# 32 destinations instead of 64 per edge group, gather indices copied on chip, and one-hots built a step earlier in a graph network kernel

## The chip, the core and the metric

The kernel runs on one core of a Trainium2 chip. The core has five engines, each with its own instruction stream: TensorE (PE in the rows, with its weight loads as PEld), VectorE (DVE), ScalarE (ACT), GpSimd (POOL) and SyncE (SP). They meet at semaphores only. DMA transfers are issued by SP and by POOL and run beside the engines. The metric is the device time of one execution in microseconds (us).

## What is computed

There are 6250 nodes with 128 features and 206250 edges (100000 in both directions and one loop per node), sorted by destination. Two layers follow each other; the change touches the first, and there the two places at which edges are worked on.

```python
row, col = edge_index                      # source and destination of each edge
ef  = relu(concat(x[row], x[col]) @ ei_w1 + ei_b1) @ ei_w2 + ei_b2
ew  = sigmoid(ef @ ew_w + ew_b)[:, 0]      # one weight per edge
out1 = layernorm(gelu(gcn(x, W1, b1, row, col, ew)))
ef  = layernorm(ef + relu(concat(out1[row], out1[col], ef) @ eu_w1 + eu_b1) @ eu_w2 + eu_b2)
ew  = sigmoid(ef @ ew_w + ew_b)[:, 0]
out2 = layernorm(gelu(gcn(out1, W2, b2, row, col, ew)))
# gcn: xw = x @ W; deg = segment_sum(ew, col) + 1; dinv = rsqrt(deg)
#      segment_sum(dinv[row] * ew * dinv[col] * xw[row], col) + dinv**2 * xw + b
```

The second layer averages the rows of each node's sources, multiplies by a weight and normalises. It has a stage of its own at the end of the program, which the change leaves alone.

## The kernel before

Everything is float32 unless a tile is named below as something else. The edges, padded to 206848, are cut into 404 groups of 512 (`GE`); a group is 4 rows of 128 edges (`SUB`), and 4 groups (`U`) make a step, so each edge stage has 101 steps (`STEPS`). Since the edges are sorted, the destinations of a group lie close together: a group starts at a base and its destinations are looked for in a window of `WIN` = 64 nodes from there. Were a group wider than the window, the whole stage would run again for the next window (`rounds`, worked out on the chip from the widest group).

**Start (L378 to L457).** SP loads the destinations as 101 rows of 2048 (`gdst_i`, L380), DVE takes each group's base off, SP stores the result (`rel_d`, L382) and the bases, loads the sources, and at the end loads two arrays in the order in which later stages want them, 128 partitions with runs of four elements (`srct`, L391, and `rel`, L395). Each of these waits for the one before it.

**Edge stage, run twice (`edge_round`).** The first run makes the first weights `ew`, the second (`update`) the second ones. POOL gathers the sources' rows out of a table with an indirect DMA per row of 128 edges, 16 in a step (`gather_rows`, L602). The four groups of a step have a slot each in `rows_gat`; POOL waits until a slot's rows of the step before were used (`free`) and stored (`s_keep`). The indices it reads lie in `idx`, two halves of two groups. SP fills a half with a DMA from `src_pad` (`load_indices`, L577) as soon as the gathers that read it have landed, and just ahead of it stores the two groups' feature rows (`keep_rows`, L586) for the sum stage. Then SP loads, for each group, the group's relative destinations broadcast to 64 partitions (L631) and the 64 window rows of the destination table (L634). From these a one-hot matrix of 64 window rows by 512 edges is made, by ScalarE in the first run (Square and Relu, L873 and L877) and by DVE in the second (L654); PE multiplies it with the window rows (L834, or L782 and L795). DVE also builds a 64 wide one-hot per row of edges (L712) with which PE adds up the weighted degrees (L820), `pd[2, 64] += wts.T @ hot`, four products a group.

**Sum stage, run twice (`sum_kept_round`).** For each step: ScalarE makes a one-hot of each edge's source (`one_hots`, L1001 and L1005, one pair for each half of the step), PE looks up `dinv` with it (`look`, L1045, two blocks of 24 products), DVE picks one entry per edge out of the looked-up rows (`pick`, L1099, 16 a step), weighs it (L1107), multiplies it into the 32 wide window one-hots (`hot_of`, L1113, into `hotw`), and makes the next window one-hots (L1090, bfloat16). PE adds up the kept rows with `hotw` as the stationary operand (`sums`, L1058), ScalarE copies the partial sums out (`stage_parts`, L1011), PE folds them (`fold_windows`, L1067), ScalarE copies again (`stage_folded`, L1016) and POOL adds the result into `acc` (L1136). SP feeds the stage with the kept rows (L980) and a broadcast of part of the source number (L974).

The order on each engine is written out by hand. In step `it` the two that matter are

```python
# PE
look(it + 1, 1 - par); sums(it, par, k); fold_windows(it - 1, 1 - par)
# ScalarE
stage_parts(it - 1, 1 - par); one_hots(it + 1, 1 - par, k + par); stage_folded(it - 1, 1 - par)
```

Names in the rows are those of the memory that a tile is cut from: `counts` holds `rows_gat`, `rows_kept`, `srcp_row` and `hotp`, `pieces` holds the one-hots, `hotw`, `parts` and, in the kernel after, `idx_all`; `pt`, `pu`, `pz` and `pd` are pairs of PSUM banks.

## Time and profile before

| | |
|---|---|
| median of the runs shown | 8200.31 us (3 runs, 8194.02 to 8200.82) |
| the profiled execution, its span | 8205.21 us, 8203.5 us |
| busy in the span | PE 66%, DVE 53%, POOL 43%, ACT 37% |
| TensorE clock granted, mean | 0.749 of full speed |
| moved by DMA | 1080.99 MB, 1162592 packets |

The shares are means over stages that differ: in the page's 40 slices POOL is at 7 tenths in slices 4 to 13 and 20 to 29, which are the two edge stages, and at 1 in slices 14 to 18 and 30 to 34, the two sum stages. So the profile is read stage by stage. A matmul's end is modelled and matmuls overlap, so the busy time of a line of PE can be longer than the time it holds the engine; where it matters, starts are compared.

### The profile page before, as it was taken

What the parts mean: (1) busy time and instruction counts of PE and PEld (TensorE: products, weight loads), DVE (VectorE), ACT (ScalarE), POOL (GpSimd) and SP (SyncE); (2) the same over time, 40 slices, a digit from 0 to 9 for tenths busy, and PEclk for the clock granted to TensorE, in tenths of its full rate; (3) what the DMA queues carried; (4) which work ended last, traced back from release to release, by engine and by line L of the source; (5) the groups of instructions that cost most, each with busy time, mean ns of one, the idle gap of its engine ahead of it and who ended that gap; (6) DMA issues with size and microseconds to landing.
All of it is one profiled execution on the core that took longest, in us unless ns stands there. A gap on an engine that the chain in (4) does not pass through costs nothing. (4 is left out here: it accounts for less than half of the span.)

```text
span 8203.5 us, 197125 instructions
## 1 busy us (share of the span) xinstructions
PE 5425.2 (66%) x47611; PEld 4266.1 (52%) x47611; DVE 4312.5 (53%) x19425; ACT 3051.7 (37%) x5286; POOL 3540.6 (43%) x4859
## 2 busy tenths in 40 slices
PE   0025545555454666647999999999766662899981
PEld 0024444444444555535666666666555552688861
DVE  1134444444444666653555555555566667888852
ACT  0013333333333344423444444444344441566640
POOL 0027777777775111105777777777411110122210
PEclk9955555555555555558999999999865555999985
DMA  0536666666664554516777777777554550000000
GB/s 35 20 103 158 158 157 160 161 159 161 159 159 113 155 153 153 153 54 168 210 212 211 210 211 209 212 211 211 136 159 154 154 153 34 13 0 0 0 16 16
DMA packets 1162592, 1080.99 MB, mean 132 GB/s; under 512 B 383996, under 2 KB 928001, under 8 KB 1161578
## 3 DMA queue, kind: packets, MB, share of 16 engines
q1 hardware_dynamic: 1007392, 656.42, 28.6%
q0 software_dynamic: 155136, 423.83, 20.6%
q8 instruction: 27, 0.44, 0.0%
q14 instruction: 37, 0.30, 0.0%
HBM read 837.53 MB, written 243.87 MB: 132 GB/s over the span
## 5 line engine op out<-in xcount | busy, mean ns | idle before, releaser
L602 POOL DMA_INDIRECT counts<-tab_p,idx x1616 | 1539.0, 952 | 1059.7 <-DMA idx<-src_pad 572.2
L602 POOL DMA_INDIRECT counts<-tab_pr,idx x1616 | 1613.1, 998 | 707.8 <-issue 449.0
L834 PE MATMUL pz<-win,pieces 64*128 64x64 f32 x3232 | 697.4, 388 | 866.9 <-DVE zl L681 720.6
L834 PEld LDWEIGHTS pz<-win,pieces 64*128 64x128 f32 x3232 | 642.1, 294 | 923.8 <-issue 921.6
L1136 POOL TENSOR_TENSOR acc<-acc,pieces 128x32 f32 x808 | 198.4, 246 | 1685.0 <-issue 1581.5
L873 ACT ACTIVATE pieces<-pieces,iota_col 64x512 f32<-64x512 f32 x404 | 288.0, 713 | 1238.1 <-DMA win<-tab_q 1238.1
L820 PE MATMUL pd<-pieces,wts 128*2 128x64 f32 x6464 | 555.3, 264 | 232.3 <-DVE acc L726 215.4
L1216 PE MATMUL pz<-counts,pieces 128*128 128x286 bf16 x4557 | 682.9, 285 | 0.1
L820 PEld LDWEIGHTS pd<-pieces,wts 128*2 128x2 f32 x6464 | 508.9, 105 | 333.4 <-DVE acc L726 314.5
L1099 DVE SCALAR_TENSOR_TENSOR pieces<-iota_t,srct,pt 128x98 f32<-128x98 f32 x1616 | 400.1, 314 | 497.8 <-PE pt L1045 497.8
L666 DVE BATCH_NORM_STATS2 st<-pz 128x6 f32<-128x64 f32 x1616 | 252.7, 219 | 767.8 <-PE pz L806 590.0
L806 PE MATMUL pz<-wv,pieces 128*128 128x65 f32 x3232 | 626.0, 276 | 0.0
L1280 POOL TENSOR_TENSOR acc<-acc,staged_sums 128x11 f32 x806 | 187.6, 233 | 974.2 <-issue 857.1
L904 ACT ACTIVATE pieces<-pu,eub 128x512 f32<-128x512 f32 x404 | 277.6, 687 | 887.3 <-PE pu L795 887.3
L805 PE MATMUL pz<-wz,pieces 128*128 128x65 f32 x3232 | 604.9, 269 | 0.8 <-ACT pieces L904 0.8
L712 DVE TENSOR_SCALAR pieces<-iota_row,rel 128x64 f32<-128x64 f32 x3232 | 604.6, 275 | 0.9
L1045 PE MATMUL pt<-counts 64*128 64x98 bf16 x4848 | 236.4, 279 | 527.8 <-ACT counts L1005 527.8
L1191 DVE TENSOR_SCALAR pieces<-cell_ids,tmpb 128x540 bf16<-128x540 f16 x1612 | 572.1, 355 | 0.0
L681 DVE TENSOR_REDUCE zl<-pieces 128x4 f32<-128x256 f32 x404 | 169.7, 420 | 750.5 <-ACT wts L893 740.0
L1216 PEld LDWEIGHTS pz<-counts,pieces 128*128 128x128 bf16 x4557 | 441.4, 97 | 102.2 <-issue 0.8
L805 PEld LDWEIGHTS pz<-wz,pieces 128*128 128x128 f32 x3232 | 491.8, 192 | 1.6 <-ACT pieces L904 1.6
L806 PEld LDWEIGHTS pz<-wv,pieces 128*128 128x128 f32 x3232 | 492.5, 193 | 0.0
(273 smaller groups left out, 10510.0 us busy)
## 6 DMA issues: line engine op xcount, KB each, us to landing
kept_d<-counts SPq DMA_DIRECT2D x808, 256.0 KB
counts<-kept_d SPq DMA_DIRECT2D x808, 256.0 KB
pieces<-rel_d SPq DMA_DIRECT2D x808, 128.0 KB
counts<-srcp_d SPq DMA_DIRECT2D x808, 64.0 KB
counts<-tab_p,idx POOLq DMA_INDIRECT x1616, 3.8
counts<-tab_pr,idx POOLq DMA_INDIRECT x1616, 4.0
win<-tab_qs SPq DMA_DIRECT2D x404, 48.0 KB
idx<-src_pad SPq DMA_DIRECT2D x404, 4.0 KB
```

The costliest lines, as they stand in the source:

```text
L602: pool.indirect_dma_start(out=rows_gat[:, u, j, 0:width], out_offset=None, in_=table, in_offset=bass.IndirectOffsetOnAxis(ap=idx[:, u // 2 ...
L666: nc.vector.bn_stats(st16[:, u * SUB + j, :], z[:, j, 0:ED])
L712: last = nc.vector.tensor_scalar(hot[:, u, j, :], iota_row[:, :], rel[:, ds(i * SUB + j, 1)], None, ALU.is_equal)
L805: nc.tensor.matmul(o, tT[:, u, j * P:(j + 1) * P], wz[:, :], start=True, stop=False)
L806: last = nc.tensor.matmul(o, uT[:, u % 2, j * P:(j + 1) * P], wv[:, :], start=False, stop=True)
L820: last = nc.tensor.matmul(pd[u % 2][0:2, u // 2 * WIN:(u // 2 + 1) * WIN], wts[:, u, j, :], hot[:, u, j, :], start=(j == 0), stop=(j == SU ...
L834: last = nc.tensor.matmul(pz[u % 2][:, j * ED:(j + 1) * ED], tT[P - WIN:P, u, j * P:(j + 1) * P], win[P - WIN:P, u, 0:ED], start=True, sto ...
L873: nc.scalar.activation(apart, rel_row[:, u, :], ACT.Square, bias=iota_col[P - WIN:P, 0:1], scale=-1.0).then_inc(s_sq, 1)
L904: nc.scalar.activation(uT[:, u % 2, :], pu[u % 2][:, :], ACT.Relu, bias=eub1[:, 0:1]).then_inc(s_urelu, 1)
L1099: last = nc.vector.scalar_tensor_tensor(junk[:, u * SUB + j, :], iota_t[:, :], srct[:, ds(i * SUB + j, 1)], looked[u][:, j * HT:(j + 1) * ...
L1191: last = nc.vector.tensor_scalar(hit_c[:, g % 2, j, :], cell_ids[:, :], code[:, ds(i * 2 + j, 1)], None, ALU.is_equal)
L1216: last = nc.tensor.matmul(pz[par][:, 0:CN], h3[:, k, t, :], counts[:, par, t, :], start=(t == 0 and k == 0), stop=(t == NT - 1 and k == 2))
```

## The change

1. `WIN` is 32. The window rows, the broadcast destinations and the one-hots lie on partitions 64 to 95 (`ED:WE`), and all operands that ended at partition 127 end at 95. The degree product is 32 columns wide, and the number of rounds is worked out by a shift of 5 instead of 6.
2. All gather indices are loaded once, at the start, into `idx_all` (128 partitions, 1616 integers each). In the edge stages ScalarE copies a step's 16 integers out of it into one of two places of `idx`, a step ahead; POOL waits for that copy once a step. The index DMAs of SP go. SP stores the kept rows group by group instead of two groups at a time.
3. In the sum stage ScalarE makes the one-hots two steps ahead instead of one.
4. `hotw` is laid out with the edges' slots inside and the 32 window places outside, so `hot_of` reads and writes in a row and PE loads its stationary operand with a step of 16 elements.

```diff
-    WIN = 64
+    WIN = 32
...
-        hotw = pieces[:, o6:o6 + 2 * U * SUB * SW].rearrange("p (s c w) -> p s c w", s=2, w=SW)
+        hotw = pieces[:, o6:o6 + 2 * U * SUB * SW].rearrange("p (s w c) -> p s w c", s=2, w=SW)
...
-        idx = sb("idx", [P, 2, 2, SUB], I32)
+        idx = sb("idx", [P, 2, U * SUB], I32)
+        o_idx = 3 * NT * D // 2 - K
+        idx_all = pieces[:, o_idx:o_idx + K].bitcast(I32)
...
                 sp.dma_start(gdst_i, dst_pad.rearrange("(p e) -> p e", p=GP)).then_inc(s_load, 16)
+                sp.dma_start(idx_all.rearrange("p (g j) -> p g j", j=SUB),
+                             src_pad.rearrange("(g p j) -> p g j", p=P, j=SUB)).then_inc(s_kept, 16)
...
-        def load_indices(sp, it, h, first, keep=None):
-
-            if not first:
-                keep_rows(sp, it - 1, h, keep)
-            sp.dma_start(idx[:, h, :, :],
-                         src_pad[ds((it * U + 2 * h) * GE, 2 * GE)].rearrange("(g p j) -> p g j", p=P, j=SUB)
-                         ).then_inc(s_idx[h], 16)
...
-            def step(it, first):
+            def step(it, par, first):
+                pool.wait_ge(s_idx, it + 1)
+                pool.nop(nofuse=True)
                 for u in range(U):
-                    if u % 2 == 0:
-                        pool.wait_ge(s_idx[u // 2], 16 * (it + 1))
-                        pool.nop(nofuse=True)
...
-                            in_offset=bass.IndirectOffsetOnAxis(ap=idx[:, u // 2, u % 2, j:j + 1], axis=0)
+                            in_offset=bass.IndirectOffsetOnAxis(ap=idx[:, par, u * SUB + j:u * SUB + j + 1], axis=0)
...
-                            if u % 2 == 0:
-                                load_indices(sp, it, u // 2, first, keep=width)
+                            if not first:
+                                keep_rows(sp, it - 1, u, width)
...
-                            sp.dma_start(win[P - WIN:P, u, 0:width], wtab[ds(firsts[u], WIN), :]
+                            sp.dma_start(win[ED:WE, u, 0:width], wtab[ds(firsts[u], WIN), :]
...
-                        nc.tensor.matmul(pu[u % 2][:, :], win[:, u, ED:PR], tT[:, u, :],
+                        nc.tensor.matmul(pu[u % 2][:, :], win[0:WE, u, ED:PR], tT[0:WE, u, :],
...
+                    def next_indices(it, par):
+                        act.wait_ge(s_z, done((it - 1) * U - 1))
+                        nc.scalar.activation(idx[:, par, :], idx_all[:, ds(it * U * SUB, U * SUB)],
+                                             ACT.Copy).then_inc(s_idx, 1)
...
                             if update:
                                 relus(it, u)
+                            if u == 1 and not last:
+                                next_indices(it + 1, 1 - par)
...
-                        if not last:
-                            one_hots(it + 1, 1 - par, k + par)
-                        if not first:
+                        if left > 2:
+                            one_hots(it + 2, par, k + 1)
+                        if before:
                             stage_folded(it - 1, 1 - par)
                     one_hots(0, 0, 0)
+                    one_hots(1, 1, 0)
...
-                                                 hotw[:, par, u * SUB + j, :],
+                                                 hotw[:, par, :, u * SUB + j],
...
-                        nc.vector.tensor_tensor(hotw[:, par, :, :], win_hit.rearrange("p w c -> p c w"),
-                                                wr[:, :].unsqueeze(2).broadcast_to([P, NS, SW]),
+                        nc.vector.tensor_tensor(hotw[:, par, :, :], win_hit,
+                                                wr[:, :].unsqueeze(1).broadcast_to([P, SW, NS]),
```

ScalarE at the head of the sum stage's loop, step 1. A name in brackets is a semaphore that the row waits for; `window_in0` to `window_in3` are the four places of the source broadcast, 0 and 1 for even steps, 2 and 3 for odd ones. Before:

```order
L1010 REGISTER_ALU [waits sum_done]
L1011 ACTIVATE pieces<-pz 128x512 [waits windows_folded]
L999 ISA
L1000 ISA [waits window_in0]
L1001 ACTIVATE pieces<-counts,neg_p 128x512 [waits source_one_hot_ready]
L1003 REGISTER_ALU
L1004 ISA [waits distance_squared]
L1005 ACTIVATE counts<-pieces 128x512 [waits dinv_rows_done]
```

And after:

```order
L1014 REGISTER_ALU [waits sum_done]
L1015 ACTIVATE pieces<-pz 128x512 [waits windows_folded]
L1003 ISA
L1004 ISA [waits window_in2]
L1005 ACTIVATE pieces<-counts,neg_p 128x512 [waits source_one_hot_ready]
L1007 REGISTER_ALU
L1008 ISA [waits distance_squared]
L1009 ACTIVATE counts<-pieces 128x512 [waits dinv_rows_done]
```

The rows are the same, but step 1 works for step 3 (odd places) where it worked for step 2 (even places).

SP at the head of the first edge stage's loop, for the first two groups of a step. Before:

```order
L586 ISA [waits rows_in0_2,rows_in0_3,rows_in0_1,rows_in0_0]
L586 DMA kept_d<-counts 512x1x128
L586 ISA [waits rows_in1_2,rows_in1_3,rows_in1_1,rows_in1_0]
L586 DMA kept_d<-counts 512x1x128
L577 ISA
L577 DMA idx<-src_pad 128x2x4
L630 REGISTER_ALU
L631 DMA pieces<-rel_d 64x512 [waits t_done]
L634 ISA
L634 DMA win<-tab_q 64x64
```

And after:

```order
L581 ISA [waits rows_in0_2,rows_in0_3,rows_in0_1,rows_in0_0]
L581 DMA kept_d<-counts 512x1x128
L625 REGISTER_ALU
L626 ISA [waits t_done]
L626 DMA pieces<-rel_d 32x512
L629 ISA
L629 DMA win<-tab_q 32x64
L581 ISA [waits rows_in1_2,rows_in1_3,rows_in1_1,rows_in1_0]
L581 DMA kept_d<-counts 512x1x128
```

The index DMA has gone, and group 0's window no longer stands behind the wait for group 1's rows.

SP at the start of the program, from the load of the destinations on. Before:

```order
L380 DMA counts<-dst_pad 101x2048
L382 DMA rel_d<-counts 101x2048 [waits dve_step]
L383 DMA base_d<-s 101x4
L384 DMA span_d<-s 101x4
L386 DMA h_sb<-src_pad 101x2048
```

And after:

```order
L382 DMA counts<-dst_pad 101x2048
L383 DMA pieces<-src_pad 128x404x4
L386 DMA rel_d<-counts 101x2048 [waits dve_step]
L387 DMA base_d<-s 101x4
L388 DMA span_d<-s 101x4
L390 DMA h_sb<-src_pad 101x2048
```

The load of all indices stands between the load of the destinations and the store of the result, on the same queue.

## Rows read from the trace of the kernel before

**Rows 1.** Windows by stage: us, busy of PE, PEld, DVE, ACT, POOL; clock; DMA share; GB/s.

```profile
557.00:2602.00 2045.00, 1038.98 (x6392) 963.73 (x6392) 830.90 (x3294) 757.21 (x908) 1539.00 (x1616) 0.54 0.63 159
...
2670.00:3542.00 872.00, 566.33 (x8888) 473.01 (x8888) 563.26 (x3536) 347.70 (x607) 99.24 (x404) 0.60 0.50 152
...
3750.00:5888.00 2138.00, 2107.51 (x14544) 1429.31 (x14544) 1070.15 (x5351) 863.43 (x1212) 1613.10 (x1616) 0.99 0.77 208
```

**Rows 2.** Line L602, the gathers: ns min/median/max, first and last start us.

```profile
L602 POOL DMA_INDIRECT counts<-tab_p,idx x1616: 940/946/1200, 557.2 to 2601.0; - x180
L602 POOL DMA_INDIRECT counts<-tab_pr,idx x1616: 941/946/1407, 3751.8 to 5861.9; - x180
```

**Rows 3.** Waits, first edge stage, 1000 to 2400 us: total us, times, longest.

```profile
POOL counts L602 <- DMA idx<-src_pad: 11.5, 23, 1.2
```

**Rows 4.** Waits, second edge stage, 4200 to 5700 us.

```profile
PE pt L777 <- DMA counts<-tab_pr,idx: 0.4, 1, 0.4
```

**Rows 5.** Timeline, second edge stage: start, us, engine, instruction, idle before and releaser.

```profile
4808.28 1.22 POOL L602 DMA_INDIRECT counts<-tab_pr,idx  x1 [0.30 <-issue]
...
4808.69 0.68 DVE L654 TENSOR_SCALAR pieces<-pieces,iota_col 64x512 f32<-64x512 f32 x1
...
4812.72 1.95 PE L820 MATMUL pd<-pieces,wts 128*2 128x64 f32 x32
```

**Rows 6.** Timeline, one step of the first sum stage.

```profile
3000.75 2.30 SPq L980 DMA_DIRECT2D counts<-kept_d  x4
...
3001.68 1.92 PE L1067 MATMUL pd<-counts,pieces 128*128 128x32 f32 x8
...
3003.73 2.56 SPq L974 DMA_DIRECT2D counts<-srcp_d  x4
3003.73 0.28 ACT L1016 ACTIVATE pieces<-pd 128x128 f32<-128x128 f32 x1 [5.14 <-PE pd L1067]
...
3006.02 1.17 PE L1045 MATMUL pt<-counts 64*128 64x98 bf16 x24 [2.42 <-ACT counts L1005]
...
3007.37 0.32 DVE L1099 SCALAR_TENSOR_TENSOR pieces<-iota_t,srct,pt 128x98 f32<-128x98 f32 x1 [2.83 <-PE pt L1045]
...
3007.59 1.17 PE L1045 MATMUL pu<-counts 64*128 64x98 bf16 x24 [0.40 <-ACT counts L1005]
...
3008.69 1.88 PE L1058 MATMUL pz<-counts,pieces 128*32 128x128 f32 x32
...
3010.49 1.08 PE L1067 MATMUL pd<-counts,pieces 128*128 128x32 f32 x8
...
3011.40 0.17 DVE L1107 TENSOR_TENSOR wr<-wd,ew 128x16 f32<-128x16 f32 x1
...
3011.76 1.07 DVE L1113 TENSOR_TENSOR pieces<-pieces,wr 128x512 f32<-128x512 bf16 x1 [0.18 <-DVE wr L1107]
...
3013.01 0.42 DVE L1090 TENSOR_TENSOR pieces<-counts,pieces 128x512 bf16<-128x512 f16 x1 [0.18 <-DVE pieces L1113]
```

**Rows 7.** Waits, first sum stage, 2700 to 3480 us.

```profile
PE pt L1045 <- ACT counts L1005: 230.5, 91, 2.6
```

**Rows 8.** Line L1113 in the first half, the sum stage's steps: first and last start.

```profile
L1113 DVE TENSOR_TENSOR pieces<-pieces,wr x101: 1070/1076/1082, 2682.0 to 3531.2; 128x512 f32<-128x512 bf16 x101
```

**Rows 9.** Lines, 440 to 452 us: busy us, mean ns of one.

```profile
L1306 DVE TENSOR_TENSOR counts<-h_sb 128x6272 f32<-128x6272 f32 x1 | 6.7, 6693 | 0.0
```

**Rows 10.** Timeline of SP's queue, start of the program.

```profile
144.63 0.23 SPq L380 DMA_DIRECT2D counts<-dst_pad  x1
186.71 0.24 SPq L382 DMA_DIRECT2D rel_d<-counts  x1
...
314.84 0.40 SPq L391 DMA_DIRECT2D srct<-srct_d  x1
346.81 0.23 SPq L394 DMA_DIRECT2D base_sb<-span_d  x1
```

**Rows 11.** Windows over the load of the destinations (columns of rows 1).

```profile
145.00:178.00 33.00, 0.00 (x0) 0.00 (x0) 0.00 (x0) 0.00 (x0) 0.00 (x0) 1.00 0.06 25
```

More of the change, by code:

```diff
@@ L981, in load, with step @@
                                          ).then_inc(s_gat[u][par], 16)
-                    def step(it, par, k, first, last):
-                        if not last:
+                    def step(it, par, k, before, left):
+                        if left > 1:
                             load(it + 1, 1 - par)
@@ L1069, in fold_windows, with step @@
                         mm.then_inc(s_fold, 1)
-                    def step(it, par, k, first, last):
-                        if not last:
+                    def step(it, par, k, before, left):
+                        if left > 1:
                             look(it + 1, 1 - par)
                         sums(it, par, k)
-                        if not first:
+                        if before:
                             fold_windows(it - 1, 1 - par)
@@ L1127, in _, with step @@
                     pool.sem_inc(s_acc, CREDIT + U)
-                    def step(it, par, k, first, last):
+                    def step(it, par, k, before, left):
                         pool.wait_ge(s_staged, done(it))
```

103 lines of the change are left out of this document (52 added, 51 removed).

## The prediction, made before the changed kernel ran

> **What bounds the kernel now.** I read the windows by stage first, then in each stage the waits, and then one step in the timeline. The reader should see in [rows 1] that three stages differ in their limit.
>
> The first edge stage: POOL is busy 1539 of 2045 us, PE 1039, and nothing else comes near. The starts of the first and last gather in [rows 2] give (2601.0 - 557.2) / 1615 = 1.266 us from gather to gather. A gather's median is 0.946 us and the gap behind it 0.30 ([rows 2, 5]), together 1.246. So POOL issues gathers with hardly a pause, 16 in a step, 20 us. The wait that the change aims at, for the indices, is 11.5 us in 23 cases over 1400 us ([rows 3]), and each holds the usual gap of 0.30.
>
> The second edge stage: (5861.9 - 3751.8) / 1615 = 1.307 us a gather ([rows 2]), 20.9 us a step. PE is busy 2108 of 2138 us here at a clock of 0.99 ([rows 1]) and waited 0.4 us in 1500 for gathered rows ([rows 4]). Two engines are full: PE without a gap, POOL at 1.246 plus some gathers that take 1.2 us, such as the one in [rows 5] beside which VectorE builds a one-hot of 0.68 us.
>
> The sum stage: PE is busy 566 of 872 us, DVE 563, ACT 348, DMA at half ([rows 1]). No engine is full, so a chain of waits sets the step. [Rows 8] give (3531.2 - 2682.0) / 100 = 8.49 us a step; the stage runs twice, 202 steps. [Rows 6] show the chain. PE's fold ends near 3003.6; ScalarE has waited 5.14 us for it and starts its copy at 3003.73, then copies the partial sums and makes the next source one-hots; PE, idle 2.42 us, starts to look up at 3006.02 when the first half is there, the second at 3007.59; then it sums (3008.69) and folds (3010.49), and the circle closes. VectorE waits 2.83 us of it for PE. PE waits for ScalarE's one-hots 230.5 us in 91 steps ([rows 7]), 2.5 a step.
>
> **The change part by part.** *One-hots two steps ahead.* The one-hots that PE's look-up needs then lie ready, made in ScalarE's step before. ScalarE still waits for the fold, but PE no longer waits for ScalarE, and two other things are next. VectorE's own step, from [rows 6]: first pick 3007.37, weighing 3011.40, hot_of 3011.76 to 3012.83, window hits 3013.01 to 3013.43; 6.06 us if the next pick follows at once. PE's own step: two look-ups of 1.17, the sums 1.88, the fold 1.92 or 1.08, some 0.15 between them: 6.3 us at the lower clock, under which the first fold ran. The second fold, of the same eight products, shows the clock up, and at twice the speed PE's step would be near 3.4. ScalarE's work is 348 / 101 = 3.4 us a step and SP's issues 2.30 + 2.56 = 4.9, so neither is the limit by itself.
>
> *hot_of in a row.* It takes 1.07 us for 512 elements now, reading with a step. A product of 6272 elements in a row takes 6.69 us ([rows 9]), so 512 would take 0.55 without any start-up; the bounds are 0.55 and 1.07, and I take 0.7, near the contiguous row. VectorE's step is then 5.7 us (5.5 to 6.1).
>
> *Strided weight load.* PE loads the 32 columns of hotw with a step of 64 bytes. No load of this kind is in the trace. The 32 products of the sums take 1.88 / 32 = 0.059 us each. Bounds: nothing, or twice that for each (the factor that hot_of pays over 0.55 for its step). I take nothing at a raised clock, since PE then has 2 us to spare.
>
> The step is thus between 5.7 (VectorE, clock up) and 6.3 (PE, clock down). A PE without gaps is what raised the clock in [rows 1], so the two will alternate: 6.0. That gives (8.49 - 6.0) x 202 = 503 us, with 5.5 and 7.1 as ends 604 and 281.
>
> The Trainium skill (SBUF — State Buffer, the note on cachelines under the DMA port swizzle) says that SBUF is read in lines of 16 bytes, wants two hits on a line for full rate and pays for each step to a new one. The trace agrees for VectorE, whose hot_of reads bfloat16 with a step of 32 bytes and takes 1.07 us. By it the new weight load pays what hot_of saves; that is the first rival below.
>
> *Indices on chip, first edge stage.* Of 11.5 us in 1400, 23 x 0.30 = 6.9 is the usual gap; the rest, 4.6 x 2045 / 1400, is 7 us. The most that POOL can win is (1.266 - 1.246) x 1616 = 32. ScalarE's copy of 16 integers is waited for by POOL a step later, some 10 us after it is due: nothing. Take -10 (0 to -32). With 32 instead of 64 window rows the instructions have the same columns or free length, apart from VectorE's degree one-hots.
>
> *Second edge stage.* The degree products, 32 in a step at 1.95 us for 64 columns ([rows 5]), become 32 columns wide: between 0 and half of it, 0.98 a step, 98 in all. POOL can give up at most (1.307 - 1.246) x 1616 = 98. But VectorE's 512 long one-hot, which stands beside the slow gathers, keeps its length. I take -30, a third, because POOL is likely next once PE is shorter; bounds 0 and -98.
>
> *Load of all indices.* It has the shape of the load of srct, which takes 346.81 - 314.84 = 32 us alone ([rows 10]). It is queued behind the load of the destinations, which moves 25 GB/s at a DMA share of 0.06, one engine of 16 ([rows 11]), until about 178. Fifteen engines do their part meanwhile; the sixteenth only then, from 178 to 210. The store of the result, issued at 186.71 on the same queue, moves 101 rows like the load and so goes to that one engine: 210 - 187 = +23 us on a serial chain. Bounds 0 (the queue does not hold it up) and +32.
>
> The Trainium skill (DMA: Bandwidth & Descriptors, the section on why a DMA increments its semaphore by 16) says that a transfer runs on the largest number of engines up to 16 that divides its outer dimension, and on the lowest-numbered ones. 101 has no such divisor but 1, and the share of 0.06 agrees. By it the sum has +23; were the rows spread over all engines, it would have about 33 / 16 = +2.
>
> **The sum**, against the profiled execution's own 8205.2 us: 8205.2 - 503 - 10 - 30 + 23 = 7685. That execution lies 5 us above the median of 8200.31, so the forecast is 7680 us.
>
> **The rivals.**
> *The weight load binds.* If every product of the sums takes 0.12 us, the sums take 3.8 and PE's step 8.2 at the lower clock, half of that at the higher. With PE full the clock would rise part of the time: 7.3 a step. 8200 - 1.2 x 202 - 17 = 7940. For it: the step of 64 bytes. Against it: at 1.88 the products already take turns in four column blocks, and PE has room at the higher clock. 0.15.
> *Data arrives late.* SP's 4.9 us of issues, in order, with waits for the sums between them, and 0.50 of the DMA share at 8.49 that becomes 0.71 at 6.0. If rows or source broadcasts come a microsecond late, the step is 7.0: 8200 - 301 - 17 = 7880. Against it: the second edge stage runs at 0.77. 0.12.
> *More than forecast.* 5.5 a step and both edge stages near their ends: 8200 - 604 - 100 + 23 = 7520. 0.11.
> *Slower.* One mechanism: the strided load of 32 columns takes so long that PE's step passes 8.49. With 4.4 us for the rest, that is from 4.1 us of sums on, 0.13 us a product, at a clock that stays low. At three times the present price PE's step is 10.0: 8200 + 1.5 x 202 - 17 = 8490. Against it: a PE without gaps has the high clock in the second edge stage. 0.04.
> That the index change does nothing is no rival but part of the forecast: its wait is not there to be removed.
>
> **How the numbers follow.** Forecast 0.58, the rivals 0.15, 0.12, 0.11 and 0.04. The forecast's own range is 5.7 to 6.3 a step with the edge and start terms at their ends, about 7600 to 7780. The range goes down to 7540, which cuts the lower part of the third rival, and up to 7940, the middle of the first: some 0.2 stays outside. A measurement of this kernel can tell about 0.2% from no change. Faster 0.95, same 0.01, slower 0.04.
>
> **What would show it.** The look-up's wait for ScalarE gone from the sum stage and hot_of near 0.7 us; step 5.7 to 6.3; the sums at about 1.9 us or less; the edge stages at 1.25 to 1.30 us a gather; rel_d's store landing some 23 us later. Wrong if the sum stage still takes over 8 us a step, if PE waits there for kept rows, or if gathers grow longer.

## The result and the profile after

The changed kernel took 7845.6 us (median of 10 runs, 7682.2 to 7982.9), the kernel before 8200.8 in the same session (8194.0 to 8209.4); the ratio is 0.942, interval 0.938 to 0.946. That ratio counts only the runs within 1.5% of the fastest, because the changed kernel's own times scatter over 300 us where those of before scatter over 15, and a run's mean granted clock falls as its time rises (0.759 at 7682 us, 0.726 at 7983). The profiled execution took 7692.5 us, span 7690.8. So there are two results: a run without a disturbance near 7680, and a scatter that the kernel before does not have.

The first view of the changed kernel is its windows by stage, in the columns of [rows 1].

```profile
578.00:2606.00 2028.00, 960.90 (x6392) 882.59 (x6392) 813.23 (x3293) 787.45 (x1008) 1535.36 (x1616) 0.50 0.56 145
2700.00:3300.00 600.00, 485.81 (x8642) 414.42 (x8635) 505.84 (x3429) 334.88 (x602) 99.00 (x403) 0.70 0.70 212
3495.00:5601.00 2106.00, 2050.94 (x14413) 1352.32 (x14414) 1025.95 (x5287) 866.76 (x1302) 1565.61 (x1616) 0.98 0.70 193
```

The next view has, for the gathers (now L596) and for the scaling of the one-hots (now L1118, in each of the two sum stages), the ns min/median/max and the first and last start. It answers to [rows 2] and [rows 8].

```profile
L596 POOL DMA_INDIRECT counts<-tab_p,idx x1616: 942/946/1198, 578.5 to 2605.5; - x180
L596 POOL DMA_INDIRECT counts<-tab_pr,idx x1616: 940/946/1448, 3495.2 to 5600.9; - x180
...
L1118 DVE TENSOR_TENSOR pieces<-pieces,wr x101: 691/693/695, 2683.4 to 3275.3; 128x512 f32<-128x512 bf16 x101
...
L1118 DVE TENSOR_TENSOR pieces<-pieces,wr x101: 691/693/696, 5690.2 to 6281.9; 128x512 f32<-128x512 bf16 x101
```

In the kernel before, the same view of the second sum stage reads:

```profile
L1113 DVE TENSOR_TENSOR pieces<-pieces,wr x101: 1070/1076/1128, 5948.8 to 6796.4; 128x512 f32<-128x512 bf16 x101
```

Set against each other, with the forecast's terms:

| | before, us | after, us | difference | forecast |
|---|---|---|---|---|
| first gather of the program | 557.2 | 578.5 | +21.3 | +23 |
| first edge stage, first to last gather | 2043.8 | 2027.0 | -16.8 | -10 |
| sum stages, first to last scaling, both | 849.2 + 847.6 | 591.9 + 591.7 | -513.2 | -503 |
| second edge stage, first to last gather | 2110.1 | 2105.7 | -4.4 | -30 |
| all four | | | -513.1 | -520 |

The span fell by 8203.5 - 7690.8 = 512.7 us, so these four places add up to it. The sum step is 5.92 us instead of 8.49. What ends the waits there has changed too (waits of the changed kernel, 2700 to 3300 us: total us, times, longest; compare [rows 7]):

```profile
ACT pieces L1005 <- DMA counts<-srcp_d: 210.4, 97, 3.3
...
PE pu L1050 <- ACT counts L1009: 50.9, 76, 0.8
PE pt L1050 <- ACT counts L1009: 46.1, 46, 2.6
...
DVE pieces L1104 <- PE pt L1050: 27.2, 41, 1.0
```

PE's look-up waits 46 us for the first one-hots where it waited 230. ScalarE now waits for the broadcast sources (srcp_d), which it did not before, 2.2 us a time.

The second edge stage gained almost nothing. Its windows in the changed kernel say why; the number before the DMA share is the granted clock.

```profile
3500.00:3580.00 80.00, 77.17 (x240) 47.38 (x241) 14.85 (x74) 15.10 (x24) 42.70 (x45) 0.50 0.48 133
3600.00:3670.00 70.00, 68.19 (x504) 44.62 (x502) 36.12 (x188) 29.71 (x45) 53.12 (x56) 1.00 0.71 197
3710.00:4690.00 980.00, 956.48 (x6867) 632.03 (x6867) 490.30 (x2528) 413.31 (x622) 741.88 (x766) 1.00 0.71 197
```

For its first 80 us TensorE ran at 0.50, the lower of its two levels (1.2 of 2.4 GHz), busy nearly without a gap, and 45 gathers went through; later 766 gathers went through in 980 us, 1.279 us each, against 1.304 in the middle of the same stage before (1304 gathers from 4000 to 5700 us). So the even part, behind the start, where the pace no longer changes, did gain (1.304 - 1.279) x 1615 = 40 us, and the slow start gave most of it back. The -4.4 of the whole stage cannot be told from nothing: in the two experiments below whose edge stages are those of the kernel before, it took 2105.9 and 2104.9 us.

### The profile page after: what moved, and what is told of

Same layout as the page of the kernel before. It is cut to its first block and busy times, and to the rows that moved or that the text cites. A ratio compares the mean times of both kernels' runs of the same rounds, so it can differ in the third digit from the quotient of the medians.

```text
span 7690.8 us, 196095 instructions
## 1 busy us (share of the span) xinstructions
PE 5162.5 (67%) x47611; PEld 4014.4 (52%) x47611; DVE 4174.8 (54%) x19425; ACT 3084.4 (40%) x5488; POOL 3490.8 (45%) x4859
## 5 line engine op out<-in xcount | busy, mean ns | idle before, releaser
L596 POOL DMA_INDIRECT counts<-tab_p,idx x1616 | 1535.8, 950 | 1067.4 <-ACT idx L920 575.2
L596 POOL DMA_INDIRECT counts<-tab_pr,idx x1616 | 1566.5, 969 | 749.3 <-issue 490.8
L829 PE MATMUL pz<-win,pieces 32*128 32x64 f32 x3232 | 784.3, 420 | 989.9 <-DMA counts<-tab_p,idx 944.7
L829 PEld LDWEIGHTS pz<-win,pieces 32*128 32x128 f32 x3232 | 717.6, 323 | 1049.6 <-issue 1039.1
L868 ACT ACTIVATE pieces<-pieces,iota_col 32x512 f32<-32x512 f32 x404 | 289.0, 715 | 1191.2 <-DMA win<-tab_q 1191.2
L800 PE MATMUL pz<-wz,pieces 96*128 96x65 f32 x3232 | 614.4, 272 | 0.8 <-ACT pieces L899 0.8
L707 DVE TENSOR_SCALAR pieces<-iota_row,rel 128x32 f32<-128x32 f32 x3232 | 567.7, 253 | 7.3
L800 PEld LDWEIGHTS pz<-wz,pieces 96*128 96x128 f32 x3232 | 500.7, 195 | 2.4 <-ACT pieces L899 2.4
L1194 DVE TENSOR_SCALAR pieces<-part_ids,ew 128x128 bf16<-128x128 bf16 x1612 | 406.3, 252 | 159.1 <-PE pt L1210 82.9
L1005 ACT ACTIVATE pieces<-counts,neg_p 128x512 f32<-128x512 bf16 x404 | 292.4, 724 | 462.7 <-DMA counts<-srcp_d 444.7
L872 ACT ACTIVATE pieces<-pieces 32x512 f32<-32x512 f32 x404 | 446.3, 1105 | 35.8
L790 PE MATMUL pu<-pieces,win 96*128 96x512 f32 x808 | 446.1, 634 | 0.0
```

Source lines behind the costliest of these rows:

```text
L596: pool.indirect_dma_start(out=rows_gat[:, u, j, 0:width], out_offset=None, in_=table, in_offset=bass.IndirectOffsetOnAxis(ap=idx[:, par, u ...
L707: last = nc.vector.tensor_scalar(hot[:, u, j, :], iota_row[:, :], rel[:, ds(i * SUB + j, 1)], None, ALU.is_equal)
L790: nc.tensor.matmul(pu[u % 2][:, :], win[0:WE, u, ED:PR], tT[0:WE, u, :], start=False, stop=True, skip_group_check=True).then_inc(s_u, 1)
L800: nc.tensor.matmul(o, tT[0:WE, u, j * P:(j + 1) * P], wz[0:WE, :], start=True, stop=False)
L829: last = nc.tensor.matmul(pz[u % 2][:, j * ED:(j + 1) * ED], tT[ED:WE, u, j * P:(j + 1) * P], win[ED:WE, u, 0:ED], start=True, stop=True)
L868: nc.scalar.activation(apart, rel_row[:, u, :], ACT.Square, bias=iota_col[ED:WE, 0:1], scale=-1.0).then_inc(s_sq, 1)
```

## The experiments

Every time below is the median of a kernel's runs, and the kernel before, run on the same chip in the same session, was between 8191 and 8203 us each time.

### Where does the scatter come from?

**The changed kernel again.**

> The changed kernel once more, unaltered, to see whether its times scatter on another chip as they did (7682 to 7983 us) and at what granted clock. Theory A (second edge stage: TensorE there now waits now and then, its clock falls to 0.5, and at 0.5 TensorE itself is the bound, so that it takes chance how long the stage stays slow): again a scatter of over 150 us, a longer time always with a lower mean clock, and in the profile stretches at 0.5 inside the second edge stage whose length makes the difference. Theory B (the scatter comes from the two sum stages, whose clock changes all the time): the sum step differs from the 5.92 us of the first profile, and the edge stage's time does not.

Measured: 7687.7 us, 7650.5 to 7975.6 over six runs. Its profiled execution was one of the longer ones, 7792.5 us, which is what was wanted. Its windows in the second edge stage:

```profile
3500.00:3840.00 340.00, 340.00 (x1277) 217.19 (x1277) 86.62 (x450) 78.38 (x117) 145.56 (x151) 0.50 0.40 112
3860.00:4800.00 940.00, 917.76 (x6585) 608.75 (x6584) 470.18 (x2423) 395.65 (x595) 711.70 (x736) 1.00 0.71 197
```

The reader should see 340.00 us busy of 340.00: at the lower level TensorE has no gap at all and is the bound, at 340 / 151 = 2.25 us a gather, and the clock stayed there all the same. Afterwards the pace is 940 / 736 = 1.277 as in the first profile, and the sum step was 5.86 us. Theory A holds, B falls: the stage took 2219.9 us from first to last gather, 114 more than in the first profile, whose execution was 100 us shorter; the two sum stages gave back most of the rest.

**64 destinations again.**

```diff
-    WIN = 32
+    WIN = 64
```
(and the shift that counts the rounds, 6 instead of 5)

> The changed kernel with 64 destinations per group again, all else as changed. In the second edge stage TensorE then has the wider degree products back and is busy nearly without a gap, as it was before (1.299 us per gather in the even part). Theory A: no stretch at 0.5 inside the stage but at its start, hardly any scatter (under 40 us), and a time near 7692 - 70 (low stretch at the start and the dip) + 30 (1.299 instead of 1.281 us, 1615 times) + 10 (edge 1) = about 7670 us, that is below the median of the changed kernel. Theory B: the scatter stays at 150 to 300 us, and the fastest run is 20 to 40 us above 7682.

Measured: 7750.5 us, 7744.2 to 7754.5. The scatter is gone, as A has it, but the time is 80 us above what I expected. The windows of this kernel, and below them its gathers' line (busy us, mean ns; idle before and what ended it):

```profile
3540.00:3660.00 120.00, 115.89 (x784) 77.72 (x783) 58.50 (x286) 47.52 (x72) 87.64 (x91) 0.99 0.74 205
3680.00:4700.00 1020.00, 993.54 (x6856) 666.56 (x6856) 510.83 (x2516) 410.94 (x617) 754.12 (x762) 1.00 0.74 205
```

```profile
L596 POOL DMA_INDIRECT counts<-tab_pr,idx x762 | 755.4, 991 | 266.2 <-issue 236.9 <-PE pu L790 14.6 <-ACT idx L904 13.5
```

The clock is up from 3540 us on, but the pace is 1020 / 762 = 1.339 us a gather, slower than the kernel before with its 64 destinations (1.304). In the second edge stage two things differ between these two kernels: the indices on chip and the order of the stores. Together they cost (1.339 - 1.304) x 1615 = 57 us: POOL's gap before a gather is 266.2 / 762 = 0.35 us instead of 0.31, part of it behind ScalarE's copy of the indices. Which of the two it is, the section on the edge stage takes up.

**More work for TensorE.**

```diff
-                        for j in range(SUB):
+                        for j in [*range(SUB)] * (2 if update else 1):
                             last = nc.tensor.matmul(pd[u % 2][0:2,
```

> The changed kernel with the degree products of the second edge stage computed twice over (the second time over the first, so the sums stay what they are): pure extra work for TensorE, some 1.1 us per step of 16 gathers or 0.07 us per gather. Theory A: TensorE is the bound again and never waits, so the clock stays up: 1.32 us per gather, about 7692 + 60 - 40 = 7710 us with a scatter under 40 us, faster than the unaltered kernel's median (7846 us) although it does more. Theory B: slower than the unaltered kernel by 60 to 110 us, with the same scatter.

Measured: 7742.9 us, 7739.9 to 7746.8. The start and the even part, in this kernel's windows:

```profile
3500.00:3580.00 80.00, 78.13 (x258) 48.33 (x259) 15.43 (x77) 16.02 (x25) 42.11 (x44) 0.50 0.47 131
3720.00:4700.00 980.00, 971.34 (x8161) 658.05 (x8160) 481.96 (x2462) 402.96 (x605) 718.91 (x744) 1.00 0.68 191
```

980 / 744 = 1.317 us a gather, as worked out, and no scatter. It lies 33 us above the expected 7710, since the slow start of the stage is still there. It is also 55 us above the median of the unaltered kernel on this chip, though 103 below the median of its first ten runs; what the extra work buys is steadiness.

**TensorE warmed up before the stage.**

```diff
                     if update:
+                        for _ in range(64):
+                            nc.tensor.matmul(pd[0][:, 0:P], ident[:, :], ident[:, :], start=True, stop=True)
                         t_of(0, 0)
```

> The changed kernel with 64 idle products (identity times identity into a bank that nobody reads then) on TensorE at the start of the second edge stage, while it waits for the first gathered rows (36 us). Theory A, in the form that the low stretch at the start of the stage (3482 to 3594 us in the first profile) comes from entering the stage at 0.5: the clock is up when the first rows come, 1615 gathers in about 2070 us instead of 2106, and a smaller scatter, 7650 to 7750 us. If the stretches at 0.5 come from the waits inside the stage alone: fastest run unchanged (7680 us), scatter unchanged. Theory B: the same, with the scatter in the sum step.

Measured: 7730.6 us, 7647.6 to 7894.1. The windows of the profiled execution (7894.1 us):

```profile
3510.00:3650.00 140.00, 134.54 (x909) 87.98 (x907) 63.88 (x323) 56.01 (x85) 103.12 (x107) 0.98 0.69 192
3660.00:4190.00 530.00, 530.00 (x2051) 340.48 (x2050) 142.73 (x753) 124.18 (x185) 218.84 (x225) 0.51 0.38 107
4200.00:4900.00 700.00, 683.09 (x4899) 451.77 (x4898) 350.38 (x1806) 294.15 (x442) 530.78 (x547) 1.00 0.71 197
```

The stage began at the high level, and after 140 us the clock fell and stayed at the lower one for 530 us. So it is not the entry alone: where in this stage the clock falls, it may be long before it comes back, or not. In the first profile a fall came after TensorE had waited 1.42 us for gathered rows (clock 0.70 from 4690 to 4700 us), and there it was back at 1.00 from 4700 us on:

```profile
4686.80 0.60 PE L772 MATMUL pt<-ident,counts 128*64 128x128 f32 x4 [1.42 <-DMA counts<-tab_pr,idx]
```

All falls inside the stage that these profiles show look like this one. In the profiles with 32 destinations and 96 rows, leaving out the doubled degree products, TensorE waited eight times between 1.42 and 1.64 us for gathered rows, and each time the clock was at 0.50 within 6 us. Five times it was back 8 to 12 us after the wait; three times (here, and in the runs with two edits and with stores in pairs below) it stayed down for 420 to 550 us.

### Which edit of the sum stages brings the gain?

**One-hots two ahead, alone in the kernel before.**

```diff
-                        if not last:
-                            one_hots(it + 1, 1 - par, k + par)
+                        if last > 2:
+                            one_hots(it + 2, par, k + 1)
...
                     one_hots(0, 0, 0)
+                    one_hots(1, 1, 0)
```

> The kernel before with one edit of the change: ScalarE makes the one-hot rows of the sum stages two steps ahead instead of one. Theory A (the sum step was a circle one-hot, look-up, picks, scaling, sums, fold, one-hot; once that is cut, VectorE's own work sets the step): the step goes from 8.49 us to the changed kernel's 5.92 plus the 0.38 us by which its scaling write is longer here (1.07 against 0.69), about 6.3 us; 200 steps of 2.2 us less make 8200 - 440 = 7760 us. Theory C (the step comes from the layout of the scaled one-hots as well): over 6.8 us, above 7860 us.

Measured: 7701.0 us, 7697.7 to 7703.8, ratio 0.939 (0.938 to 0.941). The scaling's line (L1114 here) gives (3276.4 - 2673.9) / 100 = 6.03 us a step, and 6.00 in the second stage:

```profile
L1114 DVE TENSOR_TENSOR pieces<-pieces,wr x101: 1070/1115/1161, 2673.9 to 3276.4; 128x512 f32<-128x512 bf16 x101
```

One edit of four makes 496 us, with no scatter at all. My 6.3 was too high, and that is informative: if the 5.92 us of the changed kernel had been VectorE's own work, a write longer by 0.4 us would have shown in full; only 0.1 showed. Something else holds the changed kernel at 5.92.

**The layout of the scaled one-hots, alone.**

```diff
-  hotw = ...rearrange("p (s c w) -> p s c w", s=2, w=SW)
+  hotw = ...rearrange("p (s w c) -> p s w c", s=2, w=SW)
-                                                 hotw[:, par, u * SUB + j, :],
+                                                 hotw[:, par, :, u * SUB + j],
```
(and the write of hot_of in the same order)

> The kernel before with the other edit of the sum stages alone: the scaled one-hots are written window by window (0.69 us instead of 1.07 if the layout makes that difference) and TensorE loads them as weights with a stride. Theory A: the write lies in the circle, so the step loses 0.38 us, 8.49 to 8.1, and 8200 - 75 = 8125 us; the strided load costs nothing, the products of the sums stay at 1.9 us at the lower clock. Rival (the strided load costs 0.06 us for each of 16 products): the sums take 2.9 us, the step is longer than before, and the time is above 8300 us.

Measured: 8197.2 us, ratio 1.000 (0.999 to 1.001). The write did fall to 0.69 us, and the step stayed at (3523.4 - 2674.9) / 100 = 8.49:

```profile
L1113 DVE TENSOR_TENSOR pieces<-pieces,wr x101: 691/692/694, 2674.9 to 3523.4; 128x512 f32<-128x512 bf16 x101
```

Where the 0.38 us went is seen in VectorE's waits for the look-up. In the kernel before (2700 to 3500 us) it is 233.1 / 94 = 2.48 us a step, with the new layout (2700 to 3480 us) 263.5 / 92 = 2.86:

```profile
DVE pieces L1099 <- PE pt L1045: 233.1, 94, 2.8
```

```profile
DVE pieces L1099 <- PE pt L1045: 263.5, 92, 3.2
```

The write was not on the circle; what it saved came back as a longer wait. The strided weight load cost nothing either. The products of the sums have nearly the same median in the changed kernel (L1063) and in the one with the one-hots two ahead alone, whose layout is the old one (L1059):

```profile
L1063 PE MATMUL pz<-counts,pieces x2989: 272/417/442, 2699.7 to 3250.0; 128*32 128x128 f32 x200
```

```profile
L1059 PE MATMUL pz<-counts,pieces x2940: 272/421/423, 2703.8 to 3249.8; 128*32 128x128 f32 x196
```

The loads themselves, on PEld, have a median of 177 ns in the kernel before (2700 to 3250 us) and of 173 in the kernel of this experiment, which differs by the layout alone.

**Sources a step ahead, and the start split.** These are two edits in stages that do not touch.

```diff
-                        if left > 1:
-                            load(it + 1, 1 - par)
+                        if left > 2:
+                            sources(it + 2, par)
+                        if left > 1:
+                            kept(it + 1, 1 - par)
...
-   sp.dma_start(rel_d.rearrange("(p e) -> p e", p=GP), gdst)
+   for a, b in ((0, 96), (96, GP)):
+       sp.dma_start(rel_d.rearrange("(p e) -> p e", p=GP)[a:b], gdst[a:b])
```
(the same for the other four passages over 101 partitions; the load of the sources moved up behind that of the destinations, and the load of all indices behind both)

> The changed kernel with two edits in other stages, each to be read in its own stage. In the sum stages SyncE loads the broadcast sources a step further ahead, in front of the kept rows. If ScalarE's wait for these sources (2.1 us per step in the first profile) holds the step up: 5.92 us falls to 5.6 to 5.7, 45 to 60 us less over both stages. If the bytes themselves are the bound (1.28 MB per step, 222 GB/s): 5.92 stays, or is worse. If VectorE alone is: 5.9 stays, and so would its idle share. In the start the five long loads and stores over 101 partitions, which run on one DMA engine at 25 GB/s, are split into 96 and 5 partitions, and the sources are loaded before the destinations' results are stored, the indices behind them: the first gather starts at about 430 us instead of 578 if these five passages of 16 to 33 us each were the start's length, at 540 or later if the 16-byte loads behind them are. Both together 7690 - 150 - 50 = about 7490 us for a run without a long stretch at 0.5, scatter as in the changed kernel.

Measured: 7476.0 to 7685.4 us in four runs; the scatter is that of the changed kernel, so no ratio is given and the stages are read one by one. The scaling's line (L1128 here), first and last start in the first sum stage:

```profile
L1128 DVE TENSOR_TENSOR pieces<-pieces,wr x101: 691/691/694, 2541.2 to 3098.8; 128x512 f32<-128x512 bf16 x101
```

(3098.8 - 2541.2) / 100 = 5.58 us a step, 34 us less in each stage than in the first profile, with 235 GB/s moved (222 before): neither the bytes nor VectorE alone held the 5.92, but sources that came late. Against the 5.86 us that two other profiles of this sum stage show, the gain is 0.28 instead of 0.34. ScalarE still waits for the sources, 1.8 us a step; what is gone is what its lateness cost the others. PE's waits for the one-hots fell from 94 us (2700 to 3250 us of the changed kernel) to 39, and VectorE's for the look-up from 25.9 us to none (waits of this kernel, 2560 to 3090 us):

```profile
ACT pieces L1015 <- DMA counts<-srcp_d: 175.1, 100, 2.9
PE pu L1060 <- ACT counts L1019: 25.2, 35, 0.8
PE pt L1060 <- ACT counts L1019: 13.4, 26, 0.8
```

The first gather of this profile starts at 433.5 us instead of 578.5. These 145 us belong to the split and to the new order together. What the split is worth is seen in passages whose place stayed: the load of the destinations took 47.5 us from its issue to VectorE's first step in the changed kernel (144.16 to 191.63) and 33.5 in the kernel before, and takes 6.8 here (143.34 to 150.12); the two stores of the sources took 48.6 us up to the load that waits for them (288.86 to 337.48) and take 8.0 (184.93 to 192.89).

### The edge stage

**Kept rows stored two groups at a time.**

```diff
-                            if not first:
+                            if not first and u % 2 == 0:
                                 keep_rows(sp, it - 1, u, width)
+                                keep_rows(sp, it - 1, u + 1, width)
```

> The changed kernel with SyncE storing the kept rows two groups at a time again (before the loads of every second group), as the kernel before did, instead of one group at a time. Theory D (in the second edge stage the gather of a slot waits for its kept rows to be stored, and the change put every second of these stores behind loads that wait for TensorE): gathers follow each other at 1.25 to 1.26 us instead of 1.279, the stage is 30 us shorter, TensorE runs with fewer gaps. If the order of the stores has no part in it: 1.279 us per gather as before and the same total, 7650 to 7980 us.

> The changed kernel with 64 destinations and the kept rows stored two groups at a time. With 64 destinations and one group at a time the even part of the second edge stage ran at 1.339 us per gather, while the kernel before, with 64 as well, ran at 1.304. Theory D: back at 1.304 us, so 56 us less than the 7750 us of that run, about 7690 us. If it was not the order of the stores (the copies of indices on ScalarE, say): 1.339 us still and 7750 us.

Measured: 7682.4 us (7648.4 to 7869.5) with 32 destinations, 7796.2 (two runs) with 64. Theory D falls: with 32 the even part runs at 880 / 688 = 1.279 us as before, and with 64 it is slower still, 800 / 585 = 1.368. So with 64 destinations it is not the order of the stores that makes the stage slower than before, which leaves the indices on chip with their gather loop. The windows of both (32 first) show it, and again a long stretch at 0.50:

```profile
3690.00:4100.00 410.00, 410.00 (x1575) 263.46 (x1575) 109.89 (x582) 95.76 (x142) 171.46 (x176) 0.50 0.39 108
4120.00:5000.00 880.00, 858.94 (x6181) 568.27 (x6181) 439.48 (x2275) 371.18 (x559) 664.55 (x688) 1.00 0.70 197
```

```profile
3800.00:4600.00 800.00, 768.54 (x5274) 515.13 (x5272) 391.37 (x1941) 316.29 (x477) 581.46 (x585) 1.00 0.73 201
```

**Products over 128 rows.** With 64 destinations the clock was at 1.00 within 30 us of the first gather, and twice it was back within 12 us of a fall; with doubled degree products the stage still began with 80 us at 0.50, but two falls inside it were over within 10 us. The first of these kernels differs from the changed kernel in time and in rows (the partitions of the operands, over which a product sums): with 32 destinations the products with win and wz take 96 of the array's 128 rows, and a product lasts as long with 96 as with 128 (L790 and L795, 512 columns: 622 and 620 ns on average in the even parts). So the rows can be changed alone.

```diff
-  nc.tensor.matmul(pu[u % 2][:, :], win[0:WE, u, ED:PR], tT[0:WE, u, :],
+  nc.tensor.matmul(pu[u % 2][:, :], win[:, u, ED:PR], tT[:, u, :],
...
-  nc.tensor.matmul(o, tT[0:WE, u, j * P:(j + 1) * P], wz[0:WE, :], start=True, stop=False)
+  nc.tensor.matmul(o, tT[:, u, j * P:(j + 1) * P], wz[:, :], start=True, stop=False)
```
(and rows 96 to 127 of win and tT set to zero once, before the stage)

> The changed kernel, in whose second edge stage the products that the change made 96 rows high (window rows times one-hots, and the products with wz) are taken over all 128 rows again, the last 32 of them zero: no column and no sum more, so a product lasts as long as before. Theory F (what lets the clock of TensorE come back after a wait is how much work a group has in time: columns and gaps): as the changed kernel, stretches at 0.5 of 100 to 500 us in some runs, scatter of 150 to 300 us. Theory G (it is the rows too: with 64 destinations, where these products had 128 rows, the clock came back within 48 us each time): no stretch over 50 us, scatter under 40 us, and a time of 7640 to 7690 us.

Measured: 7643.9 us, 7641.1 to 7647.2 in five runs, ratio 0.933 (0.931 to 0.934). The windows of the stage's first part:

```profile
3490.00:3520.00 30.00, 22.50 (x87) 13.00 (x87) 5.25 (x16) 4.89 (x8) 20.45 (x21) 0.62 0.56 154
3520.00:3540.00 20.00, 18.98 (x115) 12.23 (x114) 8.32 (x40) 8.26 (x13) 15.13 (x16) 1.00 0.68 198
3540.00:3900.00 360.00, 349.53 (x2528) 230.67 (x2528) 179.44 (x927) 151.11 (x228) 271.06 (x281) 1.00 0.70 196
```

The clock is up within 30 us, and the pace is 1.28 us a gather with TensorE busy 349.5 of 360 us, the same gaps as in the changed kernel. So the gaps alone do not make the long stretches: with 128 rows there was none in the profile and none that the five times would leave room for. Nor did the clock fall after the two longest waits for gathered rows, 1.35 us each, of which this is the second:

```profile
4650.14 0.60 PE L774 MATMUL pt<-ident,counts 128*64 128x128 f32 x4 [1.35 <-DMA counts<-tab_pr,idx]
```

Theory G holds as far as these runs go. It is not that a fall can't happen: in the next kernel, which has the 128 rows too, it came after one wait of 1.58 us, was over within 10 us, and did not come after one of 1.43. From first to last gather the stage takes 2070.8 us; the profiles above took 2105.7, 2219.9, 2290.3 (stores in pairs) and 2319.7 us (warmed), and those executions were longer than this one by 48, 148, 225 and 249 us, the stages by 35, 149, 220 and 249. So nearly all of the scatter is in this stage (of the first 48 us, 13 are not: the sum step was 5.86 us here and 5.92 there).

**All three edits, and the indices by DMA.** The first kernel joins the 128 rows to the two edits of stages apart. The second is the one with 128 rows, but with the loads of indices, the order of stores and the gather loop of the kernel before.

```diff
-                pool.wait_ge(s_idx, it + 1)
+                    if u % 2 == 0:
+                        pool.wait_ge(s_idx[u // 2], 16 * (it + 1))
...
-                            if not first:
-                                keep_rows(sp, it - 1, u, width)
+                            if u % 2 == 0:
+                                load_indices(sp, it, u // 2, first, keep=width)
```

> The three edits that helped, together on the changed kernel: products over 128 rows in the second edge stage, sources loaded a step ahead in the sum stages, the start's long passages split over the DMA engines. They lie in different stages, so they should add up: 7644 - 145 (first gather at 433 instead of 578 us) - 56 (2 x 100 steps of 5.576 instead of 5.855 us) = 7443 us, scatter under 20 us as with the 128 rows alone. If the clock in the second edge stage depended on something else than the rows (when the stage begins, say), the scatter of 150 us would be back and the time between 7440 and 7600 us.

> The changed kernel with the products over 128 rows, but with the gather indices loaded by SyncE's DMAs in every step as the kernel before did (two groups at a time, kept rows stored two groups at a time), so without the indices on chip: what is left of the change is 32 destinations and the sum stages' two edits. To be held against 7644 us, the same with the indices on chip. Theory H (with 64 destinations the indices on chip cost 1.339 against 1.301 us per gather in the second edge stage, as their copies stand in ScalarE's queue; they cost 21 us in the start and give back 17 us in the first edge stage): the second edge stage is not slower than 1.279 us per gather, the start is 21 us shorter, the first edge stage 17 us longer, together 7630 to 7645 us, so the indices on chip are worth nothing or less. Rival (each DMA of indices holds the gathers up in the second edge stage): over 1.29 us per gather, 7665 us or more.

Measured: 7447.3 us with all three (7441.8 to 7449.6), ratio 0.909 (0.907 to 0.910), as added up; it beats both kernels. With the indices by DMA 7647.7 us (7643.6 to 7656.6), 4 us from the 7643.9 with the indices on chip, which ran on another chip; the ratios to the kernel before, 0.9333 and 0.9325, have intervals that overlap. The gathers of the latter kernel (L602 here):

```profile
L602 POOL DMA_INDIRECT counts<-tab_p,idx x1616: 942/946/1156, 555.6 to 2581.6; - x180
L602 POOL DMA_INDIRECT counts<-tab_pr,idx x1616: 942/946/1406, 3468.0 to 5565.6; - x180
```

The first gather is 22 us earlier; the first edge stage takes 2026.0 us, as in the changed kernel; the second (5565.6 - 3468.0) / 1615 = 1.299 us a gather against 1.282 in the kernel with 128 rows and indices on chip, 27 us. The difference lies in the gathers themselves, 995 ns on average against 969, not in the gaps between them (0.30 and 0.31 us). So theory H was half wrong: with 32 destinations the indices on chip do help the second edge stage, and the start takes that back. On the whole they are worth nothing measurable here.

## Why the prediction was right, and where it was not

The forecast of 7680 us stands beside executions of 7682 to 7983; the median, 7846, is inside the range of 7540 to 7940 and 166 above the point. For the undisturbed runs the sum holds, though its terms missed by 2, 7, 10 and 26 us and in part cancel. For the median the range held by luck: it is above the forecast's own 7600 to 7780, and the range went higher for the rival of the weight load, which did not come. What brought the time there, the clock of the second edge stage, is in no rival. The 7600 is also too high for what it is said to be: with 5.7 us a step, both edge terms at their ends and nothing at the start the sum is 8200 - 564 - 130 = 7506.

*Sum stages: 503 forecast, 513 measured.* The circle was read rightly ([rows 6]), and cutting it is worth 496 us by itself. Of the two reasons for 6.0 one was wrong. VectorE's own step was put at 6.06 us with the old write and at 5.7 with the new one; measured were 6.0 (old write) and, once the sources come early, 5.58. The 0.3 that I added for TensorE at the lower clock was really something else: the changed kernel's step (5.92 us, 5.86 in two later profiles) contains 0.28 to 0.34 us of sources that come late. That is the rival "data arrives late", at a third of the microsecond that it was given. It sat in ScalarE's waits, not in the kept rows that I named as the sign.

*hot_of in a row: 0.7 us forecast, 0.69 measured.* Its worth was zero in the old circle and about 0.1 us a step in the new one.

*Strided weight load: nothing, and nothing it was* (417 ns against 421). The note on cachelines in the Trainium skill's SBUF — State Buffer had led me to a rival of 0.15. The load of 32 columns in steps of 64 bytes does not show its penalty; VectorE's access in steps of 32 bytes did (1.07 against 0.69 us).

*First edge stage: -10 forecast, -17 measured.* What made it is open. I had given the term to the indices on chip, but with the indices by DMA and 32 destinations the stage takes the same 2026.0 us; and with the indices on chip and 64 destinations it takes 2029.9, so the smaller windows are not needed for it either. The size is open too. In the run with the one-hots alone, whose edge stages are the old ones, it takes 2037.3 us, and in seven profiles with the changed stage 2027.0 to 2035.2. The first gathers with 64 destinations on chip, and of the run with the one-hots alone:

```profile
L596 POOL DMA_INDIRECT counts<-tab_p,idx x1616: 942/946/1199, 578.0 to 2607.9; - x180
```

```profile
L602 POOL DMA_INDIRECT counts<-tab_p,idx x1616: 940/946/1197, 556.7 to 2594.0; - x180
```

*Second edge stage: -30 forecast, -4 in the profile, and a loss in most runs.* This is the step that failed. Its size was about right for the even part (-40), and POOL is the next bound there, with 970 ns and a gap of 0.31 us a gather. But I carried the clock of 0.99 ([rows 1]) over to the new kernel without asking what kept it there. I wrote that with 32 rows "the instructions have the same columns or free length", which is true of their time, and took that for all there is. With 96 rows the stage began with 80 us at 0.50 in three profiles and with 340 in a fourth, and in three profiles the clock stayed down for 420 to 550 us after a fall; each 100 us so spent cost about 100 x (1 - 1.28 / 2.25) = 43.

*Start: +23 forecast, +21 measured,* and by the way that I had described. The load of all indices, issued at 144.43 us, landed 66.0 us later, at 210.4. Its last part moved 3 GB/s until then, and the store of the result, issued at 200.21 us, moved its 26 GB/s from 210 us on, where in the kernel before it did so from 187. The windows of the changed kernel, and below them that of the kernel before:

```profile
194.00:208.00 14.00, 0.00 (x0) 0.00 (x0) 5.91 (x9) 0.00 (x0) 0.00 (x0) 1.00 0.10 3
212.00:238.00 26.00, 0.00 (x0) 0.00 (x0) 0.00 (x0) 0.00 (x0) 0.00 (x0) 1.00 0.06 26
```

```profile
190.00:216.00 26.00, 0.00 (x0) 0.00 (x0) 0.00 (x0) 0.00 (x0) 0.00 (x0) 1.00 0.06 26
```

VectorE's next step, on the sources, starts at 276.84 us instead of 254.20, 22.6 later. One thing I had not foreseen: the load of the destinations, which stands ahead of the indices, also landed later (VectorE's first step starts at 191.63 instead of 178.12). That added nothing, as the store would have stood behind the indices until 210 all the same. The split kernel shows what the long passages cost: there the loads of destinations and sources together moved 231 GB/s from 144 to 150 us, where 101 rows moved 25 ([rows 11]). The rule in the Trainium skill's DMA: Bandwidth & Descriptors (why a DMA increments its semaphore by 16), that the engine count must divide the outer dimension, agrees with it: 96 rows spread, 101 did not.

## What to carry to other kernels

Look for the circle before pricing its parts: an edit on it was worth 496 us, and 0.38 us saved beside it came back as a wait to the last hundredth. When an edit makes TensorE's products smaller without making them shorter, read the granted clock stage by stage, and take several runs: a scatter that one kernel has and the other lacks is a finding, not noise. And a transfer over 101 partitions that moves 25 GB/s is worth splitting into 96 and 5 before anything cleverer is tried.

## What the runs showed of the hardware that I had not expected

In the second edge stage TensorE was busy 340.00 of 340.00 us at the lower clock level, and the clock did not rise in all that time. Rows of zeros changed it: the same products over 128 instead of 96 rows, in the same time per product, brought it up within 30 us and took the scatter from 325 us (six runs) to 6 (five runs). The third product that the change made smaller, from 64 rows to 32 (L777), kept its 32 in that run, so it does not make the long stretches by itself. Why the rows matter, how many are needed, and whether it is the wider product with win or those with wz, no run here tells; neither was it tried whether the doubled degree products help by their columns or by their length.
